# The skip term D h as a diagonal matmul into the PSUM sum over states, the gate on VectorE, mixer and quantiser loads issued earlier, and a new order of all steps

**Profiler page.** The page is one execution under the profiler, slowest core; times in us unless marked ns, Lnnn a source line. Parts: engine busy times, 40 slices in busy tenths (PEclk is TensorE's granted clock), DMA queues, the critical chain, the costliest instruction groups (busy, mean ns, idle before and its releaser), DMA issues. The chain is left out here.

```text
span 566.7 us, 6815 instructions; the slowest of 8 cores (558.0 to 566.7 us)
## 1 busy us (share of the span) xinstructions
PE 450.0 (79%) x1941; PEld 306.3 (54%) x1941; DVE 428.0 (76%) x843; ACT 359.1 (63%) x732; POOL 288.6 (51%) x449
## 2 busy tenths in 40 slices
PE   2996399999897789989769899889768776783474
PEld 2985298958663545765346555555224432452243
DVE  0333163354989999879999699989898999977884
ACT  0232214368877778999686799768977953552452
POOL 0100022101656466755636275956577676777883
PEclk9998599999999799999979979959797985596555
DMA  8806303006930017400003940000451000000001
GB/s 201 244 0 128 91 1 98 0 1 176 281 142 1 1 52 194 138 10 1 1 0 92 242 191 1 1 2 4 149 170 70 2 0 0 2 13 12 18 6 39
DMA packets 18120, 39.30 MB, mean 69 GB/s; under 512 B 3633, under 2 KB 13521, under 8 KB 17986
## 3 DMA queue, kind: packets, MB, share of 16 engines
q1 hardware_dynamic: 17826, 38.76, 23.5%
q10 hardware_dynamic: 256, 0.10, 0.1%
HBM read 37.45 MB, written 1.40 MB: 69 GB/s over the span
## 5 line engine op out<-in xcount | busy, mean ns | idle before, releaser
L1233 POOL TENSOR_TENSOR ssm_mem<-ssm_mem 128x448 f32<-128x448 f32 (+1 forms) x192 | 179.4, 952 | 101.7 <-DVE ssm_mem L1096 51.7
L688 PE MATMUL bank<-ssm_mem,ident 128*128 128x448 f32 (+1 forms) x384 | 173.7, 577 | 34.8 <-POOL ssm_mem L1233 30.6
L1096 DVE TENSOR_TENSOR_SCAN ssm_mem<-bank,ssm_mem 128x452 f32<-128x452 f32 (+1 forms) x192 | 179.0, 967 | 7.1 <-ACT bank L865 4.5
L688 PEld LDWEIGHTS bank<-ssm_mem,ident 128*128 128x128 f32 x384 | 74.1, 213 | 110.7 <-POOL ssm_mem L1233 74.7
L865 ACT ACTIVATE bank<-ssm_mem,amat 128x448 f32<-128x448 f32 (+1 forms) x192 | 109.4, 581 | 15.4 <-DVE ssm_mem L1096 12.6
L1084 DVE TENSOR_TENSOR ssm_mem<-bank,ssm_mem 128x448 f32<-128x448 f32 (+1 forms) x192 | 99.8, 553 | 9.4 <-PE bank L688 8.9
L865 ACT ACT_TABLE_LOAD x38 | 48.8, 1283 | 1.0 <-DVE bank L1073 0.3
L1196 POOL TENSOR_TENSOR small<-small,nhalf 112x2 f32<-112x2 f32 (+1 forms) x24 | 17.9, 746 | 51.8 <-DVE small L1016 51.7
L661 PE MATMUL bank<-xT,winp 96*128 96x448 f32 (+1 forms) x96 | 38.3, 534 | 5.3 <-ACT xT L799 3.0
L1211 POOL TENSOR_TENSOR h<-h,xln 112x384 f32<-112x384 f32 (+1 forms) x8 | 7.2, 895 | 64.4 <-DVE xln L1042 64.4
L805 ACT ACTIVATE xln<-h,small 112x192 f32<-112x192 f32 x42 | 21.0, 540 | 27.3 <-POOL small L1197 27.0
(11 more groups left out here) (151 smaller groups left out, 703.4 us busy)
## 6 DMA issues: line engine op xcount, KB each, us to landing
ssm_mem<-rows_scratch SPq DMA_DIRECT2D x16, 896.0 KB, 18.4
ssm_mem<-rows_scratch SPq DMA_DIRECT2D x16, 672.0 KB, 4.4
front_mem<-in_xt SPq DMA_DIRECT2D x6, 672.0 KB, 8.1
out_tiles<-h SPq DMA_DIRECT2D x6, 168.0 KB, 2.1
ssm_mem<-in_q_in SPq DMA_DIRECT2D x1, 768.0 KB, 7.4
front_mem<-in_xt SPq DMA_DIRECT2D x2, 336.0 KB, 7.1
ssm_mem<-in_x0t SPq DMA_DIRECT2D x1, 588.0 KB, 6.6
wtok<-in_w_tok SPq DMA_DIRECT2D x1, 576.0 KB, 7.3
```

The costliest lines, as they stand in the source:

```text
L688: pe.matmul(images(bank[:, YBANK, :], s), ident[:], carried(st[:, i % STBUF, :], s)[:, :, 1:], start=n == 0, stop=n == N - 1).then_inc(sem ...
L1096: dve.tensor_tensor_scan(st[:, i % STBUF, 0:n], bank[:, i % RATES, 0:n], st[:, i % STBUF, 0:n], 0.0, ALU.mult, ALU.add).then_inc(sems[name ...
L1233: pool.tensor_tensor(part, part, images(bc[:, 1, n, :], s), ALU.mult).then_inc(sems[name], 1)
```

**Starting point.**

- time, median of 3 runs: 565.32 us (563.87 to 582.07)
- profiled execution, its own time: 568.63 us
- its span, slowest core (core 6): 566.7 us (the cores: 558.0 to 566.7)
- PE busy: 450.0 us (79%)
- DVE busy: 428.0 us (76%)
- ACT busy: 359.1 us (63%)
- POOL busy: 288.6 us (51%)
- the 192 scans, DVE: 179.0 us
- the 192 `cmul`, POOL: 179.4 us
- mean granted TensorE clock, core 6: 0.869

**Reference program.**

```python
h = silu(h + conv_b[None, :, None])
...
def step(state, xs):
    dA_t, dBu_t, C_t = xs
    state = dA_t * state + dBu_t
    y = jnp.einsum('bin,bn->bi', state, C_t)
    return (state, y)
...
y = (y + h * D[None, :, None]) * silu(gate)
y = y.at[:, :, -1].multiply(feature_gating[None, :])
return jnp.einsum('bis,di->bsd', y, out_proj_w)
```

**Modification.**

- `ysum` is gone. A new PE step `skip` opens the PSUM bank of a channel block with `diag(D) @ h` (start=True), and the 16 `ssum` add to it. `skipdiag` makes the three diagonals on GpSimd, once.
- `gated` moves from GpSimd to VectorE and reads the PSUM bank. `tap` of span s+2 waits for `skip` and `u` of span s instead of `gated`.
- On SyncE the large mixer weights and all of the quantiser's loads now stand directly behind the patches of pair 1 and the feed-forward weights; the small mixer vectors go out on ScalarE's queue, once the first three loads have landed.
- `rows` of span 0 waits for three more set-up steps.
- The table `AT` is new throughout. Counted out of the two tables: ahead of the first `scan` stand 312 steps before and 299 after. In both, 9 `gelu` of group 0 and all 14 `arow` stand there. Behind the last `ssum` stand 233 steps before and 144 after; of the 14 tiles' `fi` (first matmul of the last feed-forward) it is 12 before and 5 after. `qsum 0` stood behind `arow 6`; now it stands behind `amask 4`, ahead of all `arow`.

```diff
 def scan_steps(s, c):
-    steps = [("u", s, c)]
+    steps = [("u", s, c), ("skip", s, c)]
...
-    return steps + [("ysum", s, c), ("gated", s, c)] + [("glast", s, c)] * (s % 2)
+    return steps + [("gated", s, c)] + [("glast", s, c)] * (s % 2)
...
-                    elif (g, p) == (0, 3):
-                        load(begun[3], [(winp[:], w_inp), (cw[:], conv_w), (wxp[:, :, 0:R], w_xp[:, :, 0:R]), (wxp[:, :, BROW:PROWS], w_xp[:, :, R:]), (wdt[0:R, :], w_dt)])
-                        load(begun[3], [(wdt[R:R + 1, c * 128:(c + 1) * 128], b_dt[:, c:c + 1].rearrange("p c -> c p")) for c in range(IC)], allow_slow_non_contiguous=True)
-                        load(begun[3], [(cvec[:, i, :], v) for i, v in ((0, conv_b), (2, d_skip), (3, alpha), (4, fgate))])
-                        load(rates_loaded, [(rlog, a_log), (rpick, pick_c[R:R + N, 0]), (rgath, gather_c)])
+                        load(begun[3], [(winp[:], w_inp), (wxp[:, :, 0:R], w_xp[:, :, 0:R]), (wxp[:, :, BROW:PROWS], w_xp[:, :, R:]), (wdt[0:R, :], w_dt)])
                         load(begun[4], [(qraw, q_in), (qraw2, q_out), (identb[:], identb_c), (gin[:], g_in.partition_broadcast(TT)), (gout[:], g_out.partition_broadcast(TT)),
                                         (wop[:], w_op)])
...
+                elif name == "skip":
+                    s, c = key
+                    ready(name, s, c)
+                    if s == c == 0:
+                        pe.wait_ge(*done("skipdiag"))
+                    pe.wait_ge(*done("silu", s, c))
+                    pe.matmul(images(bank[:, YBANK, :], s), ddiag[:, c, :], images(hh[:, s % 2, c, :], s), start=True, stop=False).then_inc(sems[name], 1)
...
-                    pe.matmul(images(bank[:, YBANK, :], s), ident[:], carried(st[:, i % STBUF, :], s)[:, :, 1:], start=n == 0, stop=n == N - 1).then_inc(sems[name], 1)
+                    pe.matmul(images(bank[:, YBANK, :], s), ident[:], carried(st[:, i % STBUF, :], s)[:, :, 1:], start=False, stop=n == N - 1).then_inc(sems[name], 1)
...
-                        act.wait_ge(*done("gated", s - 2, c))
+                        act.wait_ge(*done("skip", s - 2, c))
+                        act.wait_ge(*done("u", s - 2, c))
...
-                elif name == "ysum":
+                elif name == "gated":
                     s, c = key
                     dve.wait_ge(*done("ssum", last_unit(s, c)))
-                    part = hh[:, s % 2, c, 0:width(s)]
-                    dve.scalar_tensor_tensor(part, part, cvec[:, 2, c:c + 1], bank[:, YBANK, 0:width(s)], ALU.mult, ALU.add).then_inc(sems[name], 1)
+                    dve.wait_ge(*done("sg", s, c))
+                    if s and c == 0:
+                        g, p = divmod(2 * s - 1, 4)
+                        dve.wait_ge(*done("op", g, p))
+                    split = lambda ap: ap[:, 0:width(s)].rearrange("p (b j t) -> p b j t", b=GB, t=TC)
+                    dve.tensor_tensor(by_tile(yg[:, c, :], s), split(bank[:, YBANK, :]), split(sg[:, c, :]), ALU.mult).then_inc(sems[name], 1)
```

More of the change, by code:

```diff
@@ L83, in quant_steps @@
 def quant_steps():
-    return [("ratepick",), ("ratediag",), ("rategather",), ("rate0",), ("qsum", 0), ("qsum", 1), ("qtot",), ("qmean",), ("qfloor",), ("qinv",)] + [("qw", i, n) for i in range(2) for n in range(3)]
+    return [("skipdiag",), ("ratepick",), ("ratediag",), ("rategather",), ("rate0",), ("qsum", 0), ("qsum", 1), ("qtot",), ("qmean",), ("qfloor",), ("qinv",)] + [("qw", i, n) for i in range(2) for n in range(3)]
 def front_steps(g, p):
@@ L203 @@
[L203 removed]
+    setup=[70, 6, 0, 4, 5, 7, 8, 10, 12, 14, 11, 15, 17, 18, 20, 21, 29, 30, 33, 34, 23, 25, 27, 47, 50, 22, 35, 39, 48, 24, 36, 49, 52, 37, 38, 51, 53, 57, 59, 55, 65, 58, 60, 56, 66, 61, 74, 63, 69, 64, 75, 68, 71, 67, 79, 72, 77, 80, 85, 87, 82, 86, 91, 112, 114, 88, 90, 95, 102, 103, 106, 124, 139, 104, 105, 107, 109, 110, 111, 126, 142, 113, 115, 117, 119, 120, 121, 140, 146, 123, 129, 134, 125, 135, 136, 147, 148, 127, 137, 138, 141, 143, 145, 150, 151, 174, 193, 194, 183, 214, 217],
@@ new lines @@
+    quant=[157, 81, 100, 225, 226, 73, 76, 83, 92, 93, 94, 97, 98, 99, 118, 122, 149],
+    front00=[1, 2, 13, 19, 26, 28, 31, 32, 40, 42, 89, 108, 116, 153, 156, 161, 162, 163, 164, 165, 172, 173, 175, 184, 190, 185, 191, 187, 192, 198, 199, 200, 201, 208, 209, 210, 213, 227, 232],
+    back00=[923, 924, 926, 928, 929, 930, 931, 943, 1003, 947, 949, 1004, 1074, 1087, 1106, 1126, 1127, 1153, 1169, 1182, 1191, 1222, 1235, 1264, 1224, 1226, 1246, 1254, 1255, 1270, 1277, 1355, 1356, 1372, 1421, 1508, 1514, 1521, 1543, 1548, 1661],
@@ new lines @@
+    front01=[3, 41, 43, 44, 45, 54, 62, 84, 96, 128, 144, 152, 154, 166, 169, 170, 176, 177, 180, 181, 182, 186, 188, 189, 203, 197, 204, 202, 205, 207, 215, 218, 219, 220, 221, 224, 231, 233, 234],
+    back01=[938, 939, 945, 946, 948, 950, 951, 968, 1020, 995, 1028, 1070, 1124, 1137, 1184, 1193, 1383, 1422, 1717, 1757, 1780, 1789, 1790, 1791, 1796, 1797, 1800, 1814, 1825, 1833, 1826, 1834, 1848, 1853, 1855, 1861, 1884, 1887, 1923, 1924, 2103],
+    front02=[16, 78, 101, 130, 131, 132, 133, 159, 160, 167, 171, 206, 216, 230, 235, 236, 239, 240, 241, 242, 248, 251, 259, 267, 274, 269, 275, 294, 295, 318, 320, 324, 330, 343, 344, 366, 409, 426, 435],
@@ new lines @@
+    back02=[1208, 1209, 1210, 1214, 1220, 1247, 1256, 1286, 1308, 1320, 1345, 1357, 1394, 1432, 1679, 1695, 1763, 1776, 1817, 1838, 1839, 1851, 1899, 1902, 1856, 1869, 1870, 1876, 1903, 1917, 1927, 1930, 1932, 1954, 1960, 1962, 1983, 1984, 1987, 1989, 2104],
+    front03=[155, 168, 178, 179, 195, 196, 211, 212, 228, 229, 237, 238, 271, 278, 284, 289, 290, 303, 316, 333, 334, 337, 339, 361, 362, 368, 365, 369, 392, 394, 395, 396, 397, 420, 423, 451, 455],
+    back03=[1212, 1213, 1215, 1221, 1251, 1267, 1301, 1340, 1325, 1406, 1485, 1610, 1635, 1770, 1793, 1812, 1813, 1892, 1893, 1918, 1936, 1944, 1953, 1950, 1956, 1961, 1981, 1982, 1990, 2000, 2001, 2003, 2015, 2105],
@@ new lines @@
+    front10=[243, 250, 252, 262, 280, 281, 282, 283, 326, 340, 355, 390, 393, 410, 411, 437, 460, 484, 485, 498, 502, 507, 513, 514, 537, 575, 602, 582, 603, 608, 609, 615, 637, 674, 676, 714, 720, 953, 981],
+    back10=[1640, 1656, 1701, 1721, 1730, 1750, 1764, 1772, 1778, 1798, 1821, 1831, 1847, 1862, 1901, 1911, 1912, 1913, 1939, 1943, 1958, 1970, 1973, 1978, 1965, 1971, 1976, 1985, 1992, 2004, 1995, 2008, 2009, 2022, 2065, 2067, 2076, 2078, 2089, 2095, 2107],
+    front11=[264, 305, 306, 308, 322, 348, 378, 389, 456, 504, 506, 509, 532, 544, 556, 570, 585, 593, 594, 611, 620, 639, 640, 741, 744, 745, 759, 767, 775, 790, 819, 833, 836, 837, 851, 859, 942, 982, 983],
@@ new lines @@
+    back11=[1663, 1685, 1925, 1931, 1952, 1959, 1964, 1972, 1980, 1975, 1977, 1993, 1994, 1996, 2005, 2011, 2013, 2025, 2026, 2030, 2037, 2043, 2048, 2053, 2027, 2035, 2041, 2045, 2049, 2056, 2050, 2063, 2066, 2074, 2075, 2081, 2090, 2091, 2093, 2101, 2108],
+    front12=[265, 440, 447, 469, 474, 489, 517, 528, 578, 665, 671, 694, 700, 701, 724, 736, 755, 756, 765, 785, 805, 831, 841, 845, 867, 846, 869, 849, 870, 872, 873, 901, 903, 905, 920, 932, 999, 1017, 1018],
+    back12=[1986, 1988, 1991, 1997, 1998, 1999, 2006, 2007, 2012, 2010, 2014, 2018, 2019, 2023, 2024, 2032, 2034, 2036, 2044, 2046, 2052, 2054, 2062, 2064, 2047, 2055, 2058, 2061, 2068, 2069, 2073, 2079, 2080, 2082, 2083, 2085, 2092, 2094, 2099, 2106, 2110],
@@ new lines @@
+    front13=[445, 459, 477, 515, 523, 680, 728, 729, 770, 776, 780, 787, 792, 814, 860, 877, 879, 880, 881, 882, 883, 897, 899, 911, 910, 913, 912, 915, 918, 919, 921, 927, 937, 998, 1000, 1057, 1062],
+    back13=[2002, 2016, 2017, 2020, 2021, 2028, 2029, 2038, 2031, 2033, 2039, 2040, 2042, 2051, 2057, 2059, 2060, 2070, 2071, 2072, 2077, 2084, 2086, 2087, 2088, 2096, 2097, 2098, 2100, 2102, 2109, 2111, 2112, 2113],
+    mixer0=[244, 247, 254, 257, 245, 249, 255, 258, 246, 253, 256, 260, 261, 263, 266, 268, 273, 272, 293, 407, 408],
@@ new lines @@
+    rows0=[287, 292, 311, 356, 357, 383, 399, 438],
+    gate0=[270, 276, 319, 332, 331, 342],
+    scan00=[279, 307, 286, 9, 296, 288, 299, 312, 313, 321, 291, 46, 300, 297, 301, 314, 315, 336, 277, 158, 304, 298, 310, 325, 335, 338, 222, 309, 302, 317, 327, 341, 363, 223, 328, 323, 349, 351, 360, 364, 285, 329, 345, 350, 353, 367, 403, 346, 347, 352, 358, 372, 406, 354, 370, 371, 380, 384, 412, 359, 373, 375, 385, 386, 414, 376, 374, 377, 387, 388, 425, 381, 379, 398, 400, 402, 427, 382, 404, 405, 418, 419, 444, 391, 413, 417, 422, 439, 446, 401, 415, 429, 430, 443, 448, 421, 416, 431, 432, 449, 452, 424, 428, 433, 434, 450, 457, 473],
@@ new lines @@
```

(59 more changed lines are left out.)

42 lines of the change are left out of this document (removed).

**Forecast.** The prediction took in-order waits on loads to limit the head, VectorE the scans, and a chain of short steps over four engines the tail: 565.3 - 11 (head) - 8 (tail), scans near zero, = 546 us, range 532 to 560.

**Effect.** The edit saved 6.2% of the run time.

The kernel after takes 529.13 us (median of 4 runs, lowest 528.3), beside 564.6 us for the kernel before in the same session. The ratio is 0.9384, 95% interval 0.9346 to 0.9422: 6.2% faster. Executions in which the cores of one die ran at a lower clock (582.1 us before, 572.0 after) count in these two medians, which are 563.9 and 529.1 us without them, and are left out of every ratio and of the experiments' times.

The account below looks back on a forecast made before the run.

Parts of the forecast that it names:

- Head, forecast 11 us: Before the first scan: loads no longer waiting for patches to be used land near 36 to 40 us, saving 11 us.
- the 15.8 us wait: Head: ScalarE, in strict order, stands 15.8 us at the quantiser's absolute sum until the last of its loads lands.
- the 4.8 us taken off the wait: Head: part of the wait returning because the absolute sum comes earlier in the order, leaving 11 us saved.
- Scans, forecast "near zero": Scans: VectorE swaps twelve additions for like-length products, TensorE gains 7 us of matmuls in slack, GpSimd loses twelve products.
- Tail, forecast 8 us: Tail: 7 of 12 tiles' work moves under the scans; about half of VectorE's 16 us idle goes, saving 8 us.
- The way to the other side: Scans: back work makes VectorE wait some 8 us per span, four times; head saves 11; 586 us; slower: chance 0.04.
- The sum: Whole kernel: 565.3 us less 11 for the head and 8 for the tail, scans near zero, gives 546 us.

**Why the prediction was wrong.**

The forecast was 546 us (532 to 560); measured were 529.1 us. The direction was right, the gain almost twice the 19 us forecast. The main cause of the outcome is idle time of engines that wait in order, taken out in three places: at the median core VectorE's idle time fell by 33.9 us of the 35.3 us gained. The largest single part that one run isolates is the loads: with them put back late, and nothing else, the kernel took 547.1 us, 18 us more, all of it ahead of the first scan (138.1 us against 120.3).

**Head, forecast 11 us, measured 18.4: right mechanism, mis-sized.** The prediction let the quantiser's loads land near 36 to 40 us and then gave part of the 15.8 us wait back, because the sum over the weights stands earlier in the new order. The landing was right: the last load landed between 36.5 and 41.9 us over the cores. Almost nothing came back, because ScalarE reached the sum only between 38.8 and 41.9 us, just behind it; one core waited 0.4 us, the others not at all. There was no slack in that: in a run of the same order with the old addition and gate, one core stood 3.3 us at this sum. So the term that failed is the 4.8 us taken off the wait. Early loads alone, in the old order, shortened the head by 17.5 us. The kernel before lost more than the wait itself, which was 13.7 to 16.5 us over its cores. On the slowest core of each, the granted clock from 57 to 85 us, around and behind the stop, was 0.76 before and 1.00 after. That the clock makes up the difference between the wait and 17.5 us is likely, but no run separates it.

Two passages of the Trainium skill fit this. "PSUM — Partial Sum Buffer", section "Engine vs sequencer instructions", has the queues of ScalarE, VectorE and GpSimd as strictly first in, first out; the trace agrees, since one late input of ScalarE stopped the copies behind it, which then ran without a wait of their own, for 15.8 us. "DMA: Bandwidth & Descriptors", section "Anatomy of one DMA — SWDGE (gpsimd) path", says that DMA engines do not wait on semaphores, and that the wait happens on the issuing sequencer before dispatch. That section follows a transfer issued by GpSimd; on SyncE's queue the trace agrees with this point: with the loads behind the patches the last of them was issued at 49.0 us, with them ahead at 27.0 us.

**Scans, forecast "near zero": this step failed.** It counted busy time alone: an addition of 606 ns against a product of about the same length (553 ns), twelve matmuls in TensorE's slack (no harm seen), twelve products less on GpSimd. It put at nothing what the new order would do to the 25.8 us for which VectorE waited in that stage. The stage took in 17.9 us more VectorE work and grew by only 9.9 us, since 7.7 us of the idle time went (25.8 to 18.1). Of the idle time the wait of VectorE's input products for TensorE's sum, which frees their state buffers, was the largest part: 8.9 us before and 2.7 after, on the slowest core of each.

Both parts of the change share in what went. The new order with the old addition and gate, GpSimd's part well placed, had 20.0 us idle and took 538.0 us, so the order took most of the idle time, and the diagonal matmul with the gate on VectorE brings at most 9 us of the total. In the old order it brought nothing: 556.5 us, against 551.3 us with early loads alone, though that run carried 8.1 us of waits for projections it had to move. The trade of addition against product was not quite even either: VectorE was busy for 2 to 3 us less in the scans with the new arithmetic (346.2 against 349.2 us in the new order, 327.0 against 329.2 in the old one), of which the shorter step makes 0.6 us; the rest stays open.

**Tail, forecast 8 us: right.** VectorE's idle time there fell from 17.9 to 10.3 us, 7.6 us (that about half would go was put down without a working, so the closeness is in part luck), and its work did only move: 19.7 us left the tail, 17.9 us came into the scans. With 7 tiles' last feed-forward put back behind the scans the kernel took 540 us, 11 us more: at the median core the tail grew by 25.1 us and the scans shrank by 15.9.

**The way to the other side** (VectorE stalling at back work among the scans, some 8 us per span, 586 us) did not come about with the table as built. It is real all the same: hand-placed steps set directly behind their inputs cost some 7 us (chiefly the convolution behind its tap, 551.1 against 543.8 us) and some 6 us (GpSimd's gate behind the addition, 543.8 against 538.0).

**The sum** is 18.6 + 7.7 + 7.6 us of VectorE idle time and 1.6 us of its work, 35.5 us at the median core, against 11 + 0 + 8. The idle times were in the windows of the kernel before; the prediction priced two of the three.

**What to carry to other kernels.**

In a kernel whose engines run one fixed order, split the span into stages and write down the idle time of the limiting engine in each: that is what an order and an earlier load can give back, and a stage that is over 90% busy may still hold 26 us, as the scans did here. Work moved out of a tail that is a chain of short steps, into a stage that the same engine limits, saves only idle time: 25 us off the tail brought 9 us at the median core and 11 in the time. Ask of each load what queue and what wait stand ahead of its issue, and of each step that closes a reduction what its engine can do before the result is there; a few units of other work between them were worth some 6 us here.

**What the runs showed of the hardware that was not expected.**

The cores of one program differ, and their times go with their granted clocks. In the kernel before, the spans of the eight cores ran from 558.0 us (clock 0.882) to 566.7 us (0.869, the lowest of the eight); in the kernel after from 523.6 to 526.4 us, at 0.925 to 0.933. Since the time is that of the slowest core, the spread counts: the slowest lay 5.9 us above the median core before, and 0.9 us after. Which of clock and waits is the cause is not shown.

Small loads issued from a computing engine's own queue can cost that engine its start. Early loads alone took 17.5 us off the median core's head, but one core kept 5 us of it, and the time fell by only some 13 us. There ScalarE's queue, which issues eleven small loads ahead of ScalarE's own work, was at it from 9.5 to 22.0 us, against 8.5 to 15.5 us on core 1. ScalarE's first output came at 23.3 us (18.1 to 20.3 on the other cores), TensorE waited 4.3 us for the next one (0.7 on core 1), and the granted clock was 0.80 from 18 to 28 us and 0.88 from 28 to 40 us, against 1.00 in both on core 1. From 28 to 40 us TensorE was busy throughout on either core, and did 75 matmuls on the slow one and 98 on the other. Why the issues took longer there is open.
